# Second layer of a two-layer graph network: node stage over five pipeline steps, four picked tiles a chunk

## The chip, the cores and the metric

The kernel runs on one core of a Trainium2 chip. The metric is the device time of one execution in microseconds; the median of three runs is given. An engine's trace comes from one profiled execution.

## What is computed

12,500 nodes with 64 features each, 200,000 edges sorted by their target. Two graph layers follow one another, each with a residual sum and a layer norm:

```python
# layer 1
h_src = feat[src]
for r in range(num_rels):
    msg = msg + h_src * (etypes == r)[:, None] @ weight[r]
x = layernorm(x + segment_sum(msg, dst))
# layer 2
msg_in = concat([edge_emb, node_emb[senders], node_emb[receivers]])
h = silu(msg_in @ W1_msg + b1_msg)
edge_messages = h @ W2_msg + b2_msg
node_messages = segment_sum(edge_messages, receivers) / (1e-06 + degree)
hu = silu(concat([node_emb, node_messages]) @ W1_upd + b1_upd)
x = layernorm(x + hu @ W2_upd + b2_upd)
```

## The kernel before

Edges are taken in 196 groups of 1,024 (GE), each of 8 tiles (T) of 128. Four groups (U) make a chunk, and with chunk t.n the kernel also finishes 256 nodes, so there are 49 chunks (NC). Each engine has its own program. Both layers are software pipelines written by hand: `pipeline` calls a step function for i = 0, 1, 2, ... and `at(lag)` gives the group i - lag, so a stage with lag 3 works in step i on group i - 3. `chunk_of` gives a chunk only where the group is the first of its four. `unroll=LAP` makes a loop body of 16 steps; the first `peeled` x 16 steps and the last ones are straight-line code. Each step is written out per engine in program order, and an engine does nothing out of that order: a wait holds all that stands behind it. Semaphores (`wait_ge`, `wait_from`, `then_inc`) join the engines.

Layer 2 for a group t, by engine (the layer-1 loop has the same shape and is not touched, but for the constant BY_ENGINE):

- **POOL** (`gather_step`, line 545): an indirect DMA a tile fetches 128 rows of p_tab (the senders' projected features) into one of four buffers gat, once DVE has copied the group's indices (`put_idx`, line 844).
- In the last group of each chunk (`by_engine_2`) the last BY_2 = 3 tiles are not gathered. Their 384 rows are **picked** instead, column by column, from `columns`, the transposed table in SBUF, each with a computed address: ACT picks 56 (line 680, an activation over 64 partitions x 4 bytes) and DVE 40 (line 1059, an addition of zero bytes of iota, which lies in PSUM) in each of four steps, into picked_2. `node_values` loads the addresses from SBUF into registers, at most LOADED = 16 at a time. PE transposes the picks on top of its sums (line 1289).
- **DVE**: one-hot of the group's targets (line 385), the picks, the addition of the finished segment sums into a ring (line 1073, lag ADD = 4), the addition of products and gathered rows (line 1082, lag PRE = 2; for the last group of a chunk line 1081 copies the three picked tiles and 1082 adds five), the index copy for group t + 4.
- **ACT**: copy of the transposed one-hot (line 673), the picks, silu in place (line 686).
- **PE**: transposition of the one-hot (1274), edge products (1262, 1282), segment sums (1302).
- **SP**: loads of edges and of the near rows of q_tab, a row of pick addresses a chunk, the store of results.

The node stage of a chunk: ACT moves the ring's sums to xs (lag NODE = 10, line 693) and clears the ring (699). In the same step PE multiplies them (`node_a`, 1243) and DVE divides by the degree (`node_a`, 1025 to 1032). One step later ACT (`node_b`) applies silu (619), PE transposes, ACT copies (622), PE multiplies (1255, 1257), ACT takes squares and the root of their mean (606, 610, behind a table load). Two steps after the first DVE refines the inverse root and scales the result into fin (`node_c`, 875 to 1039), and SP stores it at lag STORE = 16.

```python
BY_1, BY_2 = 3, 3
ACT_2, DVE_2 = 56, 40
TR, PRE, SEG, ADD, NODE = 1, 2, 3, 4, 10
for e, at_ in node_values(dve, t, rows_2, ACT_2, DVE_2, ACT_2 + DVE_2, HALF_AT + COLUMNS_AT):
    ins = dve.tensor_tensor(as_bytes(picked_2[D:P, t.place // U % 2, e:e + 1]),
                            columns[D:P, bass.ds(at_, 4)], as_bytes(iota[D:P, 0:1]),
                            ALU.add)
```

Of the kernel before, what the change touches and what calls it, by code (L numbers as in the profile page):

```python
# [14 lines left out]
P = 128  # L15
# [10 lines left out]
EPS_MEAN = 1e-6  # L26
BY_1, BY_2 = 3, 3
BY_ENGINE = max(BY_1, BY_2)
ACT_1, DVE_1 = 68, 28
ACT_2, DVE_2 = 56, 40  # L30
LOADED = 16
# [47 lines left out]
def gnn_kernel(nc, x_rows, x_t, src_tab, dst_tab, type_tab, src_rows, edge_t, w_rel, w_msg1, b_msg1,  # L79
# [21 lines left out]
    with ExitStack() as ctx:  # L101
# [3 lines left out]
        def sem(name):  # L105
            return ctx.enter_context(nc.semaphore(name))
# [102 lines left out]
        picked_2 = apart_1[:, 1024:1024 + 2 * BY_2 * P].rearrange("p (s e) -> p s e", s=2)  # L209
        fin = apart_1[:, 512:512 + 2 * D].rearrange("p (b f) -> p b f", b=2)  # L210
        hu_t = apart_1[0:D1, 640:640 + 2 * P]

# [114 lines left out]
        f_fin = sem("f_fin")  # L327
        f_out = sem("f_out")

# [3 lines left out]
        MIDDLE = 8  # L333
        TR, PRE, SEG, ADD, NODE = 1, 2, 3, 4, 10
        STORE = 16
        block = ctx.enter_context(nc.Block())
# [66 lines left out]
        def _(sp):  # L403
# [69 lines left out]
            def store(t):  # L473
                sp.wait_ge(f_fin, t.n + 1)
                if isinstance(t.n, int) and t.n == NC - 1:
                    for b in range(parts):
                        first = (2 * t.n + b) * P
                        rows = min(P, N - first)
                        sp.dma_start(out[first:first + rows, :], fin[0:rows, b, :]).then_inc(f_out, 16)
                else:  # L480
                    sp.dma_start(out[chunk_cols(t), :].rearrange("(b p) f -> p b f", p=P),
                                 fin[:, :, :]).then_inc(f_out, 16)

            with sp.If(fits > 0):
                sp.wait_ge(m_zero, NC)
                sp.wait_ge(e_one, 1)
                for n in range(2):
                    load_rows(1, n, n, e_rows)

                def edge_step(at):  # L490
                    if t := at(0):
                        wait_from(sp, e_pre, t, U)
                        load_edges(e_ea[t.slot], t.slot, t.n)
                        base = sp.value_load(base_i[0:1, bass.ds(t.n, 1)], min_val=0, max_val=NP - W)
                        _, off = nc.values_load_multi_w_load_instructions(
                            goff_i[0:1, bass.ds(t.n * T, T)], engines=[sp.engine], min_val=0, max_val=W - WT,
                            skip_runtime_bounds_check_because="the branch has checked them")
                        for j in range(T):
                            sp.dma_start(q_near[j * WT:(j + 1) * WT, t.slot, j * D:(j + 1) * D],
                                         q_tab[bass.ds(base + off[j], WT), :]).then_inc(e_q[t.slot], 16)  # L500
                        if t.slot == U - 1 and (not isinstance(t.n, int) or t.round + 2 <= LOADS_2):
                            wait_from(sp, e_by_act, Turn(t.round, 0, 0, 0, 0), 2)
                            wait_from(sp, e_by_dve, Turn(t.round, 0, 0, 0, 0), 2)
                            sp.sem_inc(sp_turns, 1)
                            load_rows(1, t.round + 2, (t.place // U + 2) % U, e_rows)
                    if t := chunk_of(at(STORE)):
                        store(t)
                pipeline(sp, NG, STORE, edge_step, unroll=LAP)
                for s in range(U):
                    sp.wait_ge(e_rows[s], 16 * len(range(s, LOADS_2 + 1, U)))  # L510
            with sp.Else():
                with sp.Fori(0, NG) as g:
                    sp.wait_ge(g_pre, g + 1)
                    sp.sem_inc(sp_turns, 1)
                    sp.wait_ge(g_idx, g + NG)
                    load_edges(g_ea, 0, g)
                    sp.dma_start(dst_l[:, :], dst_tab[:, bass.ds(g * T, T)]).then_inc(g_ea, 16)
                pipeline(sp, NC, 0, lambda at: store(at(0)), 1)
            sp.wait_ge(f_out, 16 * (NC - 1 + parts))

# [70 lines left out]
        def _(act):  # L591
# [23 lines left out]

            def node_b(t):
                act.wait_ge(f_pre, 2 * (t.n + 1))
                wait_from(act, f_tr, t, 1)
                act.activation(hu[:, :, 0:D], pre_u[:, :, :], ACT.Silu).then_inc(f_hu, 1)
                act.wait_ge(f_tr, t.n + 1)  # L620
                wait_from(act, f_z, t, 1)
                act.activation(hu_t[:, :], nodes[0:D1, 0:2 * P], ACT.Copy).then_inc(f_hut, 1)
                deviation(t, 2 * P, D, f_z, f_ss, f_std, f_rstd)

# [43 lines left out]
            with act.If(fits > 0):  # L668
                def edge_step(at):
                    if t := at(TR):  # L670
                        act.wait_ge(e_tr, t.n + 1)
                        wait_from(act, e_pre, t, 2)
                        act.activation(oh_t[:, t.slot % 2, :], oh_ps[t.slot % 2], ACT.Copy).then_inc(e_oht, 1)  # L673
                    if is_picked(t := at(0)):
                        if t.slot == 0:
# [12 lines left out]
                    if t := chunk_of(at(NODE)):  # L688
# [7 lines left out]
                        if t.place == 0:  # L696
# [3 lines left out]
                                       ACT.Copy).then_inc(f_zero, 1)  # L700
                    if t := chunk_of(at(NODE + 1)):
                        node_b(t)
                pipeline(act, NG, NODE + 1, edge_step, unroll=LAP)
            with act.Else():
# [6 lines left out]
                def end(at):  # L711
                    t = at(0)
                    wait_from(act, f_mm, t, 1)
                    act.activation(xs[:, :], tabs[0:D1, chunk_cols(t)], ACT.Copy).then_inc(f_x, 1)
                    node_b(t)
                pipeline(act, NC, 0, end, 1)

        @block.vector
        def _(dve):
# [314 lines left out]

            def node_c(t):
                inverse_deviation(t, f_std, f_rstd, f_fin)
                if not (isinstance(t.n, int) and t.n == 0):
                    dve.wait_ge(f_out, t.n * 16)
                dve.tensor_tensor(fin[:, :, :], by_block(nodes[:, 2 * P:2 * P + 2 * D]),
                                  over_features(rstd[:, :]), ALU.mult).then_inc(f_fin, 1)  # L1040

            with dve.If(fits > 0):
                for s in range(U):
                    put_idx(s, s, e_idx)
                dve.memset(r[:, :, :, D:D1], 1.0)
                dve.memset(q_near[:, :, :], 0).then_inc(e_one, 1)
                starts = [None] * U

                def edge_step(at):
# [24 lines left out]
                    if t := at(PRE):  # L1074
                        dve.wait_ge(e_pre, t.n + 1)
                        dve.wait_ge(e_gat[t.slot], gathered_2(t))
                        wait_from(dve, e_seg, t, U)
                        n, more = by_pool_2(t), BY_2 if by_engine_2(t) else 0
                        ps = pre[t.slot % 2][:, :].rearrange("p (t f) -> p t f", t=T)
                        if more:  # L1080
                            dve.tensor_copy(r[:, t.slot, n:n + more, 0:D], ps[:, n:n + more, :])
                        dve.tensor_tensor(r[:, t.slot, 0:n, 0:D], ps[:, 0:n, :], gat[:, t.slot, 0:n, 0:D],  # L1082
# [3 lines left out]
                    if t := chunk_of(at(NODE)):  # L1086
                        if t.place == 0:
# [3 lines left out]
                            dve.tensor_tensor(xs[:, 0:W], ring[:, 0:W], ring[:, RING:RING + W], ALU.add)\  # L1091
                                .then_inc(f_over, 1)
                        node_a(t)
                    if t := chunk_of(at(NODE + 2)):
                        node_c(t)
                pipeline(dve, NG, NODE + 2, edge_step, unroll=LAP)
            with dve.Else():
# [15 lines left out]
                def end(at):  # L1113
                    node_a(at(0))
                    node_c(at(0))
                pipeline(dve, NC, 0, end, 1, peeled=2)

        @block.tensor
        def _(pe):
# [126 lines left out]

            def node_b(t):
                pe.wait_ge(f_hu, t.n + 1)
                for b in range(2):
                    mm = pe.transpose(nodes[:, b * P:(b + 1) * P], hu[:, b, :], ident[:, :])  # L1250
                mm.then_inc(f_tr, 1)
                pe.wait_ge(f_hut, t.n + 1)
                for b in range(2):
# [12 lines left out]
            with pe.If(fits > 0):  # L1266
# [3 lines left out]
                def edge_step(at):  # L1270
# [22 lines left out]
                    if t := at(SEG):  # L1293
# [11 lines left out]
                        mm.then_inc(e_seg, 1)  # L1305
                    if t := chunk_of(at(NODE)):
                        if t.place == 0:
                            pe.wait_ge(f_over, t.lap + 1)
                        node_a(t)
                    if t := chunk_of(at(NODE + 1)):  # L1310
                        node_b(t)
                pipeline(pe, NG, NODE + 1, edge_step, unroll=LAP)
            with pe.Else():
# [6 lines left out]
                def end(at):  # L1320
                    node_a(at(0))
                    node_b(at(0))
                pipeline(pe, NC, 0, end, 1, peeled=2)
# [45 lines left out]
```

## Time and profile before

| | |
|---|---|
| median of 3 runs | 3627.45 us (3623.62 to 3627.84) |
| the profiled execution's own time | 3623.26 us |
| its span, first to last instruction | 3621.5 us |
| layer 1, layer 2 | to about 1820 us, from about 1825 us |
| busy: PE, DVE, ACT, POOL | 65%, 64%, 81%, 74% |
| granted TensorE clock, mean | 0.662 |

Busy time leaves out register, branch, semaphore and DMA-issuing instructions, so an engine whose sequencer loads a register shows as idle, and that idle time is put down to "issue". Where successive instructions overlap, a group's busy time is less than its count by the mean of one.

### The profile page before, as it was taken

To read this page: it belongs to the slowest core of one execution; us is meant where nothing else is said; L and a number is where in the kernel's file an instruction comes from. 1 tells how busy PE (TensorE), PEld (TensorE's weight loads), DVE (VectorE), ACT (ScalarE), POOL (GpSimd) and SP (SyncE) were. 2 spreads that over 40 slices of the span, in tenths; PEclk is the share of its full clock that TensorE was granted. 3 is DMA by queue.
4 is the path that set the end of the run, shared out by engine and by line. 5 is a ranking of instruction groups with operands and counts; after the bars stand their busy time and mean duration, and the time that the engine had idled before them with its cause. 6 is when DMAs were issued, how large, how long until landed. Compare 5 with 4: busy or idle time off the path is not lost.

```text
span 3621.5 us, 90359 instructions
## 1 busy us (share of the span) xinstructions
PE 2371.7 (65%) x11637; PEld 1729.0 (48%) x11638; DVE 2303.6 (64%) x16118; ACT 2923.9 (81%) x25112; POOL 2690.9 (74%) x2855
## 2 busy tenths in 40 slices
PE   3776666666667666766756666666666676666665
PEld 2554444444445444544444545544455454445454
DVE  7777777777777777777555555555555555555552
ACT  5988888888888888888478888888888888888884
POOL 7777777777777777777667777777777777777775
PEclk8666666676766666667666666666666666666666
DMA  4111111111111111111122222222222222222221
GB/s 100 31 31 32 30 32 31 32 31 32 30 32 30 32 31 32 31 32 30 27 66 62 62 63 62 62 61 64 61 61 64 62 63 62 60 64 61 60 65 37
DMA packets 213057, 172.87 MB, mean 48 GB/s; under 512 B 141116, under 2 KB 141376, under 8 KB 212432
## 3 DMA queue, kind: packets, MB, share of 16 engines
q0 software_dynamic: 90912, 93.28, 13.5%
q1 hardware_dynamic: 121440, 74.02, 8.0%
q14 instruction: 539, 4.42, 0.4%
q10 hardware_dynamic: 144, 0.80, 0.1%
q8 instruction: 22, 0.36, 0.0%
HBM read 158.00 MB, written 9.79 MB: 46 GB/s over the span
## 4 chain that ended last, share of the span: by engine, by line
POOL 67%; issue 25%; DVE 2%; ACT 2%; PE 1%; SPq 1%; DMA 1%; POOLq 1%; DVEq 0%; ACTq 0%
POOL gat L545 67%; ACT apart L680 1%; SPq L421 1%; DVE picked L933 1%; DMA gat<-p_tab,idx 0%; DVEq L373 0%; DVE apart L1059 0%; DVE apart L865 0%; DVE agg L964 0%; PE bank L1149 0%; DMA row_tab<-onehot 0%; DVE agg L1082 0%; POOLq L558 0%; POOLq L61 0%; PE bank L1255 0%
## 5 line engine op out<-in xcount | busy, mean ns | idle before, releaser
L545 POOL DMA_INDIRECT gat<-p_tab,idx x1419 | 1339.0, 944 | 464.7 <-issue 429.0
L545 POOL DMA_INDIRECT gat<-x_rows,idx x1390 | 1311.5, 944 | 429.7 <-issue 422.1
L636 ACT ACTIVATE picked<-columns 64x4 uint8 x13056 | 1303.4, 190 | 159.4 <-issue 153.6
L680 ACT ACTIVATE apart<-columns 64x4 uint8 x10752 | 1057.6, 186 | 72.5 <-issue 68.9
L1059 DVE TENSOR_TENSOR apart<-columns,bank 64x4 uint8<-64x4 uint8 x7680 | 644.9, 191 | 261.3 <-issue 260.0
L1214 PE MATMUL bank<-onehot,apart 128*128 128x128 f32 x3126 | 647.5, 371 | 0.0
L1214 PEld LDWEIGHTS bank<-onehot,apart 128*128 128x128 f32 x3126 | 553.1, 266 | 132.1 <-issue 132.1
L1149 PE MATMUL bank<-agg,w_st 128*64 128x256 f32 x784 | 284.8, 543 | 344.7 <-DVE agg L964 344.7
L964 DVE TENSOR_TENSOR agg<-bank,agg 128x512 f32 x392 | 271.3, 692 | 314.3 <-PE bank L1214 214.2
L933 DVE TENSOR_TENSOR picked<-columns,bank 64x4 uint8<-64x4 uint8 x5376 | 401.3, 144 | 33.7 <-issue 16.6
L1149 PEld LDWEIGHTS bank<-agg,w_st 128*64 128x64 f32 x784 | 150.9, 200 | 464.0 <-DVE agg L964 353.6
L1262 PE MATMUL bank<-w_ea,agg 128*128 128x128 f32 x1564 | 344.9, 394 | 2.8 <-ACT agg L673 2.8
L1262 PEld LDWEIGHTS bank<-w_ea,agg 128*128 128x128 f32 x1564 | 329.8, 309 | 4.4 <-ACT agg L673 3.8
L1282 PE MATMUL bank<-agg 128*128 128x512 f32 x392 | 313.0, 894 | 0.0
L1209 PE MATMUL bank<-lists 1*128 1x512 bf16 x392 | 195.4, 498 | 171.4 <-DVE apart L865 153.5
L1302 PE MATMUL bank<-onehot,agg 128*65 128x16 f32 x3126 | 292.3, 238 | 0.0
L1302 PEld LDWEIGHTS bank<-onehot,agg 128*65 128x65 f32 x3126 | 272.3, 180 | 18.2
L865 DVE TENSOR_TENSOR apart<-gat,bank 128x1024 f32<-128x1024 f32 x196 | 217.9, 1112 | 81.3 <-DMA gat<-x_rows,idx 79.4
L1082 DVE TENSOR_TENSOR agg<-bank,gat 128x512 f32<-128x512 f32 x196 | 124.4, 635 | 213.0 <-DMA gat<-p_tab,idx 130.5
L385 DVE TENSOR_TENSOR onehot<-bank,key 128x1024 f32<-128x1024 f32 x196 | 237.6, 1212 | 25.4 <-issue 25.0
L1300 PEld LDWEIGHTS bank<-lists 1*65 1x65 bf16 x196 | 22.8, 116 | 410.4 <-issue 410.1
L1243 PE MATMUL bank<-w_fin,xs 65*128 65x65 f32 x196 | 54.2, 430 | 219.0 <-ACT xs L693 185.0
(142 smaller groups left out, 2176.9 us busy)
## 6 DMA issues: line engine op xcount, KB each, us to landing
agg<-edge_t SPq DMA_DIRECT2D x196, 256.0 KB
agg<-q_tab SPq DMA_DIRECT2D x1568, 4.0 KB
gat<-p_tab,idx POOLq DMA_INDIRECT x1419
gat<-x_rows,idx POOLq DMA_INDIRECT x1390, 2.5
p_tab<-p_st SPq DMA_DIRECT2D x49, 64.0 KB
q_tab<-q_st SPq DMA_DIRECT2D x49, 64.0 KB
columns<-x_t SPq DMA_DIRECT2D x1, 3125.0 KB, 28.9
new_x<-apart SPq DMA_DIRECT2D x48, 64.0 KB
```

The source lines that it names most:

```text
L385: return eng.tensor_tensor(out_ap.rearrange("p (t w) -> p t w", t=T), iota[:, 0:width].rearrange("p (a w) -> p a w", a=1).to_broadcast([P, ...
L545: pool.indirect_dma_start(to, None, table, bass.IndirectOffsetOnAxis(ap=index, axis=0))\
L636: ins = act.activation(as_bytes(picked_1[:, t.place // U % 2, e:e + 1]), columns[0:D, bass.ds(at_, 4)], ACT.Copy)
L680: ins = act.activation(as_bytes(picked_2[D:P, t.place // U % 2, e:e + 1]), columns[D:P, bass.ds(at_, 4)], ACT.Copy)
L933: ins = dve.tensor_tensor(as_bytes(picked_1[:, t.place // U % 2, e:e + 1]), columns[0:D, bass.ds(at_, 4)], as_bytes(iota[0:D, 0:1]), ALU.add)
L964: dve.tensor_tensor(win, ps, win, ALU.add).then_inc(r_acc, 1)
L1059: ins = dve.tensor_tensor(as_bytes(picked_2[D:P, t.place // U % 2, e:e + 1]), columns[D:P, bass.ds(at_, 4)], as_bytes(iota[D:P, 0:1]), ALU ...
L1149: mm = pe.matmul(mid_ps[0:D, 0:2 * P], w_st[:, k, :], cols[:, k, :], start=(k == 0), stop=(k == HR - 1 and t.place > 0))
L1214: mm = pe.matmul(to[:, :, bass.ds(at_[j], WT)], apart[:, t.slot % 2, j, :], hot.rearrange("p (k n) -> p k n", n=WT), start=False, stop=(j ...
L1262: mm = pe.matmul(ps[:, j * D:(j + 2) * D], ea[:, slot, j // 2 * P:(j // 2 + 1) * P], w_ea[:, :], start=(j == 0), stop=stop and j == T - 2)
L1282: mm = pe.matmul(pre[t.slot % 2][:, 0:n], oh_t[:, t.slot % 2, :], q_near[:, t.slot, 0:n], start=False, stop=not by_engine_2(t))
L1302: mm = pe.matmul(ps[:, bass.ds(at_[j], WT)], r[:, t.slot, j, :], hot_near(t)[:, j * WT:(j + 1) * WT], start=False, stop=(j == tiles(t) - 1))
```

## The change

Three things in the second layer:

1. BY_2 = 4: the last four tiles of a chunk are picked, 512 columns, 64 a group on ACT and 64 on DVE. POOL gathers four tiles of that group instead of five. The unused part of gat is set to zero once, and DVE adds it to the products, so the copy of the picked tiles goes.
2. The node stage is spread over five steps: ACT's xs at NODE = 11, PE's and DVE's node_a at NODE + 1, ACT's silu (ahead of its picks) and copy with PE's transposition between them at NODE + 2, PE's product and ACT's squares and root at NODE + 3, DVE's node_c at NODE + 4.
3. Results go to two buffers fin with a semaphore each; STORE = 19; DVE and SP peel two laps.

```diff
-BY_1, BY_2 = 3, 3
+BY_1, BY_2 = 3, 4
 BY_ENGINE = max(BY_1, BY_2)
-ACT_2, DVE_2 = 56, 40
+ACT_2, DVE_2 = 64, 64
...
-        fin = apart_1[:, 512:512 + 2 * D].rearrange("p (b f) -> p b f", b=2)
-        hu_t = apart_1[0:D1, 640:640 + 2 * P]
+        fin = apart_1[:, 512:512 + 4 * D].rearrange("p (s b f) -> p s b f", s=2, b=2)
+        hu_t = apart_1[0:D1, 768:768 + 2 * P]
...
-        f_out = sem("f_out")
+        f_out = sems("f_out", 2)
...
-        TR, PRE, SEG, ADD, NODE = 1, 2, 3, 4, 10
-        STORE = 16
+        TR, PRE, SEG, ADD, NODE = 1, 2, 3, 4, 11
+        STORE = 19
...
-            def node_b(t):
+            def node_hidden(t):
                 act.wait_ge(f_pre, 2 * (t.n + 1))
                 wait_from(act, f_tr, t, 1)
                 act.activation(hu[:, :, 0:D], pre_u[:, :, :], ACT.Silu).then_inc(f_hu, 1)
+
+            def node_turned(t):
                 act.wait_ge(f_tr, t.n + 1)
                 wait_from(act, f_z, t, 1)
                 act.activation(hu_t[:, :], nodes[0:D1, 0:2 * P], ACT.Copy).then_inc(f_hut, 1)
+
+            def deviation_2(t):
                 deviation(t, 2 * P, D, f_z, f_ss, f_std, f_rstd)
...
+                    if t := chunk_of(at(NODE + 2)):
+                        node_hidden(t)
                     if is_picked(t := at(0)):
...
-                    if t := chunk_of(at(NODE + 1)):
-                        node_b(t)
-                pipeline(act, NG, NODE + 1, edge_step, unroll=LAP)
+                    if t := chunk_of(at(NODE + 2)):
+                        node_turned(t)
+                    if t := chunk_of(at(NODE + 3)):
+                        deviation_2(t)
+                pipeline(act, NG, NODE + 3, edge_step, unroll=LAP)
...
+
+                dve.memset(gat[:, U - 1, T - BY_2:, 0:D], 0)
...
-                        n, more = by_pool_2(t), BY_2 if by_engine_2(t) else 0
+                        n = tiles(t)
                         ps = pre[t.slot % 2][:, :].rearrange("p (t f) -> p t f", t=T)
-                        if more:
-                            dve.tensor_copy(r[:, t.slot, n:n + more, 0:D], ps[:, n:n + more, :])
                         dve.tensor_tensor(r[:, t.slot, 0:n, 0:D], ps[:, 0:n, :], gat[:, t.slot, 0:n, 0:D],
                                           ALU.add).then_inc(e_sum, 1)
...
+                    if t := chunk_of(at(NODE + 1)):
                         node_a(t)
-                    if t := chunk_of(at(NODE + 2)):
-                        node_c(t)
-                pipeline(dve, NG, NODE + 2, edge_step, unroll=LAP)
+                    if t := chunk_of(at(NODE + 4)):
+                        node_c(t, t.lap * (LAP // U // 2) + t.place // 2)
+                pipeline(dve, NG, NODE + 4, edge_step, unroll=LAP, peeled=2)
...
-                    if t := chunk_of(at(NODE)):
+                    if t := chunk_of(at(NODE + 1)):
                         if t.place == 0:
                             pe.wait_ge(f_over, t.lap + 1)
                         node_a(t)
-                    if t := chunk_of(at(NODE + 1)):
-                        node_b(t)
-                pipeline(pe, NG, NODE + 1, edge_step, unroll=LAP)
+                    if t := chunk_of(at(NODE + 2)):
+                        node_turn(t)
+                    if t := chunk_of(at(NODE + 3)):
+                        node_z(t)
+                pipeline(pe, NG, NODE + 3, edge_step, unroll=LAP)
```

How this moves instructions, at two places. First DVE, a plain step of the second layer's loop, from the one-hot to the addition into the ring. TENSOR_LOAD is the register load of pick addresses, `apart` here is picked_2, `agg` the ring. Before:

```order
L385 TENSOR_TENSOR onehot<-bank5,dloc 128x128
L373 TENSOR_LOAD onehot
L1059 TENSOR_TENSOR apart<-columns,bank5 64x4 x16
L373 TENSOR_LOAD onehot
L1059 TENSOR_TENSOR apart<-columns,bank5 64x4 x16
L373 TENSOR_LOAD onehot
L1059 TENSOR_TENSOR apart<-columns,bank5 64x4 x8
L1073 ISA [waits e_acc,e_seg]
L1073 TENSOR_TENSOR agg<-bank0,agg 65x128
```

The same step with the change (line 1059 is 1074 there, 1073 is 1088):

```order
L385 TENSOR_TENSOR onehot<-bank5,dloc 128x128
L373 TENSOR_LOAD onehot
L1074 TENSOR_TENSOR apart<-columns,bank5 64x4 x16
L373 TENSOR_LOAD onehot
L1074 TENSOR_TENSOR apart<-columns,bank5 64x4 x16
L373 TENSOR_LOAD onehot
L1074 TENSOR_TENSOR apart<-columns,bank5 64x4 x16
L373 TENSOR_LOAD onehot
L1074 TENSOR_TENSOR apart<-columns,bank5 64x4 x16
L1088 ISA [waits e_acc,e_seg]
L1088 TENSOR_TENSOR agg<-bank0,agg 65x128
```

Three loads and 40 picks have become four loads and 64 picks, all between the one-hot and the additions.

Second ACT, where it works on a chunk's nodes. Before, behind the silu of a group (686), all in one step (`w_st` is the node's hidden value, bank4 PE's results):

```order
L686 ACTIVATE agg<-agg 128x8x64 [waits e_sum]
L619 ACTIVATE w_st<-apart 128x2x64 [waits f_tr,f_pre]
L622 ACTIVATE apart<-bank4 65x256 [waits f_z,f_tr]
L606 ACTIVATE sq,ss<-bank4 128x64 [waits f_ss,f_z]
L606 ACTIVATE sq,ss<-bank4 128x64 [waits f_ss]
L610 ACT_TABLE_LOAD [waits f_rstd]
L610 ACTIVATE std<-ss,eps 128x2 [waits f_ss]
```

With the change, two steps; the rows of picks between line 622 and line 695, and those between 680 and 695 of the next step, are cut:

```order
L622 ACTIVATE w_st<-apart 128x2x64 [waits f_tr,f_pre]
...
L695 ACTIVATE agg<-agg 128x8x64 [waits e_sum]
L627 ACTIVATE apart<-bank4 65x256 [waits f_z,f_tr]
L678 REGISTER_ALU
L680 ACTIVATE agg<-bank7 128x128 [waits e_pre,e_tr]
...
L695 ACTIVATE agg<-agg 128x8x64 [waits e_sum]
L608 REGISTER_ALU [waits f_z]
L609 ACTIVATE sq,ss<-bank4 128x64 [waits f_ss]
```

The silu, the copy and the squares, which each wait for PE's answer to the one ahead, now have the picks or a whole step of a group between them.

## Rows read from the trace of the kernel before

**Rows 1.** The page: busy time of each engine, its share, instructions.
```profile
PE 2371.7 (65%) x11637; PEld 1729.0 (48%) x11638; DVE 2303.6 (64%) x16118; ACT 2923.9 (81%) x25112; POOL 2690.9 (74%) x2855
```

**Rows 2.** The page: the chain that ended last, shares by engine.
```profile
POOL 67%; issue 25%; DVE 2%; ACT 2%; PE 1%; SPq 1%; DMA 1%; POOLq 1%; DVEq 0%; ACTq 0%
```

**Rows 3.** Groups by line and shape, 2700 to 3500 us: count, busy, mean, idle before.
```profile
L545 POOL DMA_INDIRECT gat<-p_tab,idx x641 | 604.9, 944 | 195.4 <-issue 194.2 <-DVE idx L844 1.2
L680 ACT ACTIVATE apart<-columns 64x4 uint8 x4966 | 488.5, 186 | 30.3 <-issue 28.6
...
L1082 DVE TENSOR_TENSOR agg<-bank,gat 128x512 f32<-128x512 f32 x66 | 45.4, 688 | 73.1 <-DMA gat<-p_tab,idx 49.8 <-PE bank L1282 16.7 <-issue 3.9
...
L1082 DVE TENSOR_TENSOR agg<-bank,gat 128x320 f32<-128x320 f32 x22 | 10.5, 477 | 0.0
...
L1081 DVE COPY agg<-bank 128x192 f32<-128x192 f32 x22 | 7.6, 344 | 0.0
```

**Rows 4.** Busy time by stretch: width, then PE, PEld, DVE, ACT, POOL, clock, DMA.
```profile
2700.00:3500.00 800.00, 531.09 (x2922) 397.99 (x2922) 460.79 (x4160) 667.89 (x5391) 604.83 (x641) 0.65 0.27 62
```

**Rows 5.** Waits, 2700 to 3500 us: who <- whom, total us, times, longest.
```profile
DVE apart L1059 <- issue: 120.0, 195, 1.2
...
DVE deg L1025 <- PE bank L1243: 70.5, 20, 5.0
...
DVE agg L1082 <- DMA gat<-p_tab,idx: 49.8, 25, 3.3
ACT sq L606 <- PE bank L1257: 42.0, 20, 2.1
...
ACT apart L622 <- PE bank L1250: 17.2, 22, 0.8
...
DVE agg L1082 <- PE bank L1282: 16.7, 10, 2.1
...
DVE onehot L385 <- PE bank L1302: 11.4, 13, 1.7
...
DVE deg L1025 <- issue: 4.1, 2, 2.2
DVE agg L1082 <- issue: 3.9, 6, 1.1
...
DVE agg L1082 <- PE bank L1302: 2.4, 1, 2.4
```

**Rows 6.** DVE's timeline, one step: start, length, instruction, count, idle before it.
```profile
3001.43 0.28 DVE L385 TENSOR_TENSOR onehot<-bank,dloc 128x128 f32<-128x128 f32 x1
3002.53 1.35 DVE L1059 TENSOR_TENSOR apart<-columns,bank 64x4 uint8<-64x4 uint8 x16 [0.81 <-issue]
3004.21 1.98 DVE L1059 TENSOR_TENSOR apart<-columns,bank 64x4 uint8<-64x4 uint8 x24 [0.33 <-issue]
3006.22 0.29 DVE L1073 TENSOR_TENSOR agg<-bank,agg 65x128 f32 x1
```

**Rows 7.** DVE's timeline at the jump back to the loop's start.
```profile
2393.76 0.29 DVE L385 TENSOR_TENSOR onehot<-bank,dloc 128x128 f32<-128x128 f32 x1 [3.03 <-issue]
```

**Rows 8.** DVE's timeline at the layer's first steps.
```profile
1826.27 0.23 DVE L385 TENSOR_TENSOR onehot<-bank,dloc 128x128 f32<-128x128 f32 x1
1829.43 1.35 DVE L1059 TENSOR_TENSOR apart<-columns,bank 64x4 uint8<-64x4 uint8 x16 [2.93 <-issue]
...
1835.42 1.35 DVE L1059 TENSOR_TENSOR apart<-columns,bank 64x4 uint8<-64x4 uint8 x16 [0.33 <-issue]
```

**Rows 9.** ACT's timeline, 3014 to 3021 us: a step's picks, a table load.
```profile
3014.11 5.50 ACT L680 ACTIVATE apart<-columns 64x4 uint8 x56
3019.62 1.28 ACT L686 ACT_TABLE_LOAD   x1
```

**Rows 10.** Timeline of the end: POOL's last gather, DVE's last addition of gathered rows.
```profile
3595.14 0.94 POOL L545 DMA_INDIRECT gat<-p_tab,idx  x1 [0.30 <-issue]
...
3598.05 0.36 DVE L1082 TENSOR_TENSOR agg<-bank,gat 128x192 f32<-128x192 f32 x1 [2.00 <-DMA gat<-p_tab,idx]
```

More of the change, by code:

```diff
@@ L474, in store @@
                 sp.wait_ge(f_fin, t.n + 1)
+                k = t.place % 2
                 if isinstance(t.n, int) and t.n == NC - 1:
@@ L478, in store @@
                         rows = min(P, N - first)
-                        sp.dma_start(out[first:first + rows, :], fin[0:rows, b, :]).then_inc(f_out, 16)
+                        sp.dma_start(out[first:first + rows, :], fin[0:rows, k, b, :]).then_inc(f_out[k], 16)
                 else:
                     sp.dma_start(out[chunk_cols(t), :].rearrange("(b p) f -> p b f", p=P),
-                                 fin[:, :, :]).then_inc(f_out, 16)
+                                 fin[:, k, :, :]).then_inc(f_out[k], 16)
             with sp.If(fits > 0):
@@ L507, in edge_step @@
                         store(t)
-                pipeline(sp, NG, STORE, edge_step, unroll=LAP)
+                pipeline(sp, NG, STORE, edge_step, unroll=LAP, peeled=2)
                 for s in range(U):
                     sp.wait_ge(e_rows[s], 16 * len(range(s, LOADS_2 + 1, U)))
+                for k in range(2):
+                    sp.wait_ge(f_out[k], 16 * (len(range(k, NC - 1, 2)) + (parts if k == (NC - 1) % 2 else 0)))
             with sp.Else():
@@ L518, in _ @@
                 pipeline(sp, NC, 0, lambda at: store(at(0)), 1)
-            sp.wait_ge(f_out, 16 * (NC - 1 + parts))
+                sp.wait_ge(f_out[0], 16 * (NC - 1 + parts))
         @block.gpsimd
@@ L714, in end @@
                     act.activation(xs[:, :], tabs[0:D1, chunk_cols(t)], ACT.Copy).then_inc(f_x, 1)
-                    node_b(t)
+                    node_hidden(t)
+                    node_turned(t)
+                    deviation_2(t)
                 pipeline(act, NC, 0, end, 1)
@@ L1033, in node_a, with node_c @@
                                              ALU.mult, ALU.add).then_inc(f_pre, 1)
-            def node_c(t):
+            def node_c(t, stored):
                 inverse_deviation(t, f_std, f_rstd, f_fin)
-                if not (isinstance(t.n, int) and t.n == 0):
-                    dve.wait_ge(f_out, t.n * 16)
-                dve.tensor_tensor(fin[:, :, :], by_block(nodes[:, 2 * P:2 * P + 2 * D]),
+                if not (isinstance(stored, int) and stored == 0):
+                    dve.wait_ge(f_out[t.place % 2], stored * 16)
+                dve.tensor_tensor(fin[:, t.place % 2, :, :], by_block(nodes[:, 2 * P:2 * P + 2 * D]),
                                   over_features(rstd[:, :]), ALU.mult).then_inc(f_fin, 1)
@@ L1114, in end @@
                     node_a(at(0))
-                    node_c(at(0))
+                    node_c(at(0), at(0).n)
                 pipeline(dve, NC, 0, end, 1, peeled=2)
@@ L1245, in node_a, with node_turn @@
                 mm.then_inc(f_mm, 1)
-            def node_b(t):
+            def node_turn(t):
                 pe.wait_ge(f_hu, t.n + 1)
@@ L1251, in node_b, with node_z @@
                 mm.then_inc(f_tr, 1)
+            def node_z(t):
                 pe.wait_ge(f_hut, t.n + 1)
@@ L1309, in edge_step @@
                         node_a(t)
-                    if t := chunk_of(at(NODE + 1)):
-                        node_b(t)
-                pipeline(pe, NG, NODE + 1, edge_step, unroll=LAP)
+                    if t := chunk_of(at(NODE + 2)):
[3 more added lines that the diff above has]
+                pipeline(pe, NG, NODE + 3, edge_step, unroll=LAP)
             with pe.Else():
@@ L1321, in end @@
                     node_a(at(0))
-                    node_b(at(0))
+                    node_turn(at(0))
+                    node_z(at(0))
                 pipeline(pe, NC, 0, end, 1, peeled=2)
```

## Prediction

> **What bounds the kernel now.** I read the page first: over the whole span PE, DVE, ACT and POOL are all 64% to 81% busy [rows 1], so the shares settle nothing; the chain that ended last is 67% POOL gathers and 25% issue time [rows 2]. The change touches only the second layer, from about 1825 us to the end, so the rest is read there, in its steady part from 2700 to 3500 us. The groups by line and shape [rows 3] show 641 gathers in 800 us. A chunk (four groups of 1,024 edges) has 32 tiles, 29 of them gathered by POOL, so the window holds 641 / 29 = 22.1 chunks of 36.2 us. The gathers' busy time and the idle time before them add to 800.3 us, nearly all of that idle is issue, and only 1.2 us is a wait for DVE's index copies [rows 3]: POOL never rests, and its pitch of 800 / 641 = 1.25 us a gather sets the time.
>
> **How near the others are** decides this case. ACT is busy for 667.9 us of the window [rows 4], 30.2 us a chunk. DVE is busy for 460.8 us, 20.9 us a chunk, but that is not what it needs. The waits [rows 5] divide the other 339 us: 150.8 us is for others (DMA of the gathered rows 49.8; PE 70.5, 16.7, 11.4 and 2.4), and 8.0 us of issue stands before the same two instructions (3.9 and 4.1), which I count with it. What is left, 800 - 158.8 = 641.2 us, or **29.0 us a chunk**, is DVE's own: work, its register loads (120.0 us of issue before the picks, line 1059), waits for its own results, and the jump at the end of each 16-step loop (3.03 us before line 385 [rows 7]).
>
> One step of DVE shows what the picks cost [rows 6]. After the one-hot, 0.81 us passes until the first pick, since its address register has to be loaded. Sixteen picks take 1.35 us; then 0.33 us of nothing; then 24 picks take 1.98 us. The order of DVE shows a TENSOR_LOAD ahead of every sixteen. So a batch of 16 followed by another full load costs 3004.21 - 3002.53 = 1.68 us, not 1.35: the sequencer, not the arithmetic, sets the pace.
>
> **The change, part by part.**
>
> *POOL.* 48 groups gather one tile less: 48 x 1.25 = 60 us less POOL time; its chunk falls to 28 x 1.25 = 34.9 us.
>
> *DVE picks.* Per step 40 become 64, in four full batches: 3 x 1.68 + 1.35 = 6.39 us from the first pick to the last, where it was 3.66 us (3002.53 to 3006.19). That is +2.73 us a step, **+10.9 us a chunk**. Bounds: with every gap hidden 24 picks more cost 1.98 us [rows 6], 7.9 us a chunk; should each of the loads between batches leave the full 0.81 us gap, the third and fourth batch cost 1.0 us more a step, 14.8 us a chunk. I take 10.9, since the gap of 0.33 us behind 16 picks recurs in the straight-line steps [rows 8].
>
> *DVE additions.* In the last group of a chunk the copy of three tiles (0.34 us) goes, and the addition is over 512 elements instead of 320 (688 for 477 ns [rows 3]): -0.1 us. The zeroing of the unused part of gat is done once, under 1 us.
>
> *DVE's new need* is 29.0 + 10.9 - 0.1 = **39.8 us a chunk**, more than POOL's 34.9 and more than today's 36.2. Every piece is serial on one engine, so no other engine covers it.
>
> *ACT.* 56 picks become 64 a step at 488.5 us / 4966 = 98 ns each [rows 3]: +0.8 us, +3.2 us a chunk, to 33.4 us busy; with 1.4 us of idle time before its picks (30.3 / 22.1 [rows 3]) 34.8 us. That would have been tight against POOL, but lies under DVE's 39.8.
>
> *Spreading the node stage.* ACT's waits for PE inside the stage (42.0 and 17.2 us [rows 5]) go, 2.7 us a chunk, as does DVE's wait for PE before line 1025 (70.5 us, 3.2 us a chunk). Both are idle time of engines that wait for POOL in the end, so by itself this is worth nothing now; its use would be to let ACT keep under 34.9. What is late next: ACT's silu of the node waits for DVE's node_a, which comes at the end of DVE's previous step, and the squares, the table load (1.28 us [rows 9]) and the root stand at a step's end. DVE does not wait on these for a full step of about 10 us, so they cost nothing while ACT's sum is 5 us below DVE's.
>
> *PE, SP, stores.* PE is busy 531.1 / 22.1 = 24.0 us a chunk [rows 4]; one more transposition of picks, to four from three, is far from making it a bound. Stores go to two buffers and are still issued four steps behind the result: zero, covered by the same four steps. SP's row load grows from 384 to 512 numbers of four bytes once a chunk: zero. Ahead of layer 1 the row table grows by a third, one DMA that the start waits for: 1 us.
>
> **The sum**, from the profiled execution (span 3621.5 us). DVE's first one-hot of the layer starts at 1826.27 [rows 8], +1 for the table. Then 48 chunks x 39.8 = 1910.4 us. The first steps lack the work of groups not yet there (two additions with index copies, four ring additions and a register load, three node_a and three node_c): some 13 pieces of 0.3 to 1.2 us, estimated at -10 us, against +2 for the slow first load [rows 8]. Two laps of 16 are peeled now, which with the ends spares two jumps: -6. The last pick step so ends near 3724 us. It releases the indices of group 193; 8 + 8 + 3 gathers of 1.25 us follow, 23.7 us, and 2.0 us for the rows to land (POOL's last gather ends at 3596.1, DVE goes on at 3598.05 [rows 10]). From there the end took 23.4 us; with the stage spread, the root of chunk 46 and two table loads fall behind that point: +6. Together 3724 + 23.7 + 2.0 + 29.4 = 3779 us of span, +158. The profiled execution's own time was 3623.3 us, 1.8 above its span, and 4.2 below the median of the runs (3627.45). So **3784 us**, 4.3% slower.
>
> **Rivals.**
>
> *DVE fits and POOL stays the bound (faster).* For: DVE looks 58% busy, and 7 us a chunk of it is waiting. Its price is one number, DVE's added time a step: below (34.9 - 29.0 + 0.1) / 4 = 1.5 us the gathers still decide and the 60 us are won: 3567 us. Against: 24 picks at the 1.98 us that they take in rows 6 exceed that with no gap at all. The Trainium skill, Perfetto Trace Analysis, Optimizing Scalar/DVE Operations, gives about 60 ns of overhead for a DVE instruction on SBUF; by that 24 picks cost 1.4 us and this rival would hold, and the trace disagrees with 82 ns each. Chance 0.08.
>
> *The loads between batches hide (slower by little).* If engine time alone counts, a DVE chunk is 29.0 + 7.9 - 0.1 = 36.8 us: 48 x 3.0 us less than the forecast, 3640 us. For: ACT runs its 56 picks with no gap [rows 9]; against: a DVE pick is shorter, and the 0.33 us stands there each time. The Trainium skill, Advanced Engine Details and Errata, Sequencer and Instruction Queues, says that other engine instructions can be read and queued while the sequencer works on a control instruction; by that rule the load would vanish behind the queue and this rival would hold, and the gap in rows 6 speaks against it. Chance 0.07.
>
> *ACT and DVE hold each other up (slower still).* ACT's step with the root takes some 11 us against DVE's 9 to 10; if each chunk passes 1.6 us of it on, 48 x 1.6 = 77 us more, 3861 us. For: silu waits for DVE's addition and PE's segment sums for silu; against: a step of slack in both directions. Chance 0.07.
>
> *The change not doing what it says* is excluded by the order: 28 gathers, 64 and 64 picks stand in it.
>
> **Chances.** Forecast 0.78, 0.08, 0.07, 0.07 as above. What a measurement of this kernel can tell from no change is about 0.2%, 7 us. Faster 0.08 is the first rival; same 0.03 is the part of the second that ends within those 7 us; slower is the rest, 0.78 + 0.07 + 0.04 = 0.89. The range reaches down to 3720 (a good 1.3 us a chunk cheaper than worked out, part of the gaps hidden) and up to 3840 (1.2 us dearer: longer loads, some coupling); it leaves out the first two rivals and the third, 2 in 10.
>
> **What would show it.** Right: in the steady part a chunk of some 39.8 us; DVE with almost no wait for DMA or PE, four runs of 16 picks with 0.33 us between them, more issue time before the picks; POOL gathers at the same 1.25 us pitch in runs, then waiting for DVE's index copies, some 5 us a chunk; ACT waiting for DVE's additions; the chain that ended last made of DVE and its issue time. Wrong: POOL still with issue alone before its gathers; or 64 picks in under 5.5 us; or DVE waiting for PE or ACT. The end after the last gather should be some 6 us longer.

## The result, and the profile after

The change is slower: 3750.2 us (median of 4, 3748.62 to 3753.75) against 3627.6 us, a ratio of 1.034 (95% interval 1.0322 to 1.0358). The forecast was 3784 us, its range 3720 to 3840.

The page of the changed kernel has the busy time by engine, and the chain that ended last, by engine and by line:

```profile
PE 2443.8 (65%) x11733; PEld 1800.3 (48%) x11734; DVE 2684.7 (72%) x20679; ACT 3071.7 (82%) x26648; POOL 2652.5 (71%) x2807
...
DVE 35%; POOL 34%; issue 23%; DVEq 6%; SPq 1%; PE 1%; DMA 1%; POOLq 0%; ACT 0%; ACTq 0%
POOL gat L548 34%; DVE apart L1074 26%; DVEq L373 5%; DVE agg L1095 3%; DVE agg L1088 1%; DVE onehot L385 1%; SPq L421 1%; DVE idx L857 1%; DMA row_tab<-onehot 0%; DVEq L857 0%; DVE picked L946 0%; PE bank L1163 0%; DVE step L894 0%; DVE ap
```

Against [rows 2] POOL's share of the chain has halved. What is left of it is layer 1; in layer 2 DVE's picks (L1074), the register loads ahead of them (DVEq L373) and issue time have taken its place. The busy shares would not have told: DVE rises only from 64% to 72% [rows 1].

The steady part, 2700 to 3500 us, groups by line and shape:

```profile
L548 POOL DMA_INDIRECT gat<-p_tab,idx x570 | 539.0, 946 | 264.9 <-issue 168.1 <-DVE idx L857 96.9
L689 ACT ACTIVATE apart<-columns 64x4 uint8 x5187 | 514.1, 187 | 40.9 <-issue 39.6
L1074 DVE TENSOR_TENSOR apart<-columns,bank 64x4 uint8<-64x4 uint8 x5200 | 440.6, 184 | 171.4 <-issue 170.6
...
L1095 DVE TENSOR_TENSOR agg<-bank,gat 128x512 f32<-128x512 f32 x81 | 55.0, 679 | 1.2 <-issue 1.0
```

570 gathers at 28 a chunk are 20.4 chunks, **39.3 us each** (here and below, a window's gathers by those of a chunk), where it was 36.2. POOL waits 96.9 us for DVE's index copies, which was 1.2 [rows 3]; DVE's addition, which waited 49.8 us for gathered rows and 16.7 for PE, now waits for nobody. DVE's largest idle time is issue before its picks, 171 us for 120 [rows 5]. One step of DVE shows it (the timeline, as [rows 6]):

```profile
3005.14 0.29 DVE L385 TENSOR_TENSOR onehot<-bank,dloc 128x128 f32<-128x128 f32 x1
3006.32 1.35 DVE L1074 TENSOR_TENSOR apart<-columns,bank 64x4 uint8<-64x4 uint8 x16 [0.88 <-issue]
3008.00 1.35 DVE L1074 TENSOR_TENSOR apart<-columns,bank 64x4 uint8<-64x4 uint8 x16 [0.33 <-issue]
3009.68 1.35 DVE L1074 TENSOR_TENSOR apart<-columns,bank 64x4 uint8<-64x4 uint8 x16 [0.33 <-issue]
3011.37 1.35 DVE L1074 TENSOR_TENSOR apart<-columns,bank 64x4 uint8<-64x4 uint8 x16 [0.34 <-issue]
3012.73 0.29 DVE L1088 TENSOR_TENSOR agg<-bank,agg 65x128 f32 x1
...
3013.90 0.29 DVE L385 TENSOR_TENSOR onehot<-bank,dloc 128x128 f32<-128x128 f32 x1
```

The four runs of 16 stand 1.68 us apart and take 6.4 us from first to last. Some steps have a gap of 0.6 to 0.7 us among them; the mean over the window is 6.6 us, where 40 picks took 3.8 before. A plain step is 8.76 us long; four such with the node work and the jump make the chunk.

### The profile page after: what moved, and what is told of

Same layout as the page of the kernel before. It is cut to its first block, busy times and chain, and to the rows that moved or that the text cites. A ratio compares the mean times of both kernels' runs of the same rounds, so it can differ in the third digit from the quotient of the medians.

```text
span 3748.4 us, 96647 instructions
## 1 busy us (share of the span) xinstructions
PE 2443.8 (65%) x11733; PEld 1800.3 (48%) x11734; DVE 2684.7 (72%) x20679; ACT 3071.7 (82%) x26648; POOL 2652.5 (71%) x2807
## 4 chain that ended last, share of the span: by engine, by line
DVE 35%; POOL 34%; issue 23%; DVEq 6%; SPq 1%; PE 1%; DMA 1%; POOLq 0%; ACT 0%; ACTq 0%
POOL gat L548 34%; DVE apart L1074 26%; DVEq L373 5%; DVE agg L1095 3%; DVE agg L1088 1%; DVE onehot L385 1%; SPq L421 1%; DVE idx L857 1%; DMA row_tab<-onehot 0%; DVEq L857 0%; DVE picked L946 0%; PE bank L1163 0%; DVE step L894 0%; DVE apart L1045 0%; DVE step L891 0%
## 5 line engine op out<-in xcount | busy, mean ns | idle before, releaser
L548 POOL DMA_INDIRECT gat<-p_tab,idx x1371 | 1296.4, 946 | 620.8 <-issue 401.7
L1074 DVE TENSOR_TENSOR apart<-columns,bank 64x4 uint8<-64x4 uint8 x12288 | 1040.7, 185 | 399.4 <-issue 397.5
L689 ACT ACTIVATE apart<-columns 64x4 uint8 x12288 | 1217.5, 187 | 99.4 <-issue 96.1
L1228 PE MATMUL bank<-onehot,apart 128*128 128x128 f32 x3126 | 629.4, 364 | 0.0
L1316 PE MATMUL bank<-lists 1*65 1x128 bf16 x196 | 50.8, 259 | 606.1 <-ACT agg L695 590.4
L1278 PE MATMUL bank<-w_ea,agg 128*128 128x128 f32 x1564 | 366.6, 412 | 3.3 <-ACT agg L680 2.4
L1298 PE MATMUL bank<-agg 128*128 128x512 f32 x392 | 339.6, 966 | 0.0
L1318 PE MATMUL bank<-onehot,agg 128*65 128x16 f32 x3126 | 337.4, 255 | 0.0
L1318 PEld LDWEIGHTS bank<-onehot,agg 128*65 128x65 f32 x3126 | 316.9, 205 | 19.4
L695 ACT ACTIVATE agg<-agg 128x512 f32<-128x512 f32 x196 | 123.1, 628 | 142.2 <-DVE agg L1095 141.4
```

The lines of the kernel that those rows point to most:

```text
L548: pool.indirect_dma_start(to, None, table, bass.IndirectOffsetOnAxis(ap=index, axis=0))\
L689: ins = act.activation(as_bytes(picked_2[D:P, t.place // U % 2, e:e + 1]), columns[D:P, bass.ds(at_, 4)], ACT.Copy)
L1228: mm = pe.matmul(to[:, :, bass.ds(at_[j], WT)], apart[:, t.slot % 2, j, :], hot.rearrange("p (k n) -> p k n", n=WT), start=False, stop=(j ...
L1278: mm = pe.matmul(ps[:, j * D:(j + 2) * D], ea[:, slot, j // 2 * P:(j // 2 + 1) * P], w_ea[:, :], start=(j == 0), stop=stop and j == T - 2)
L1298: mm = pe.matmul(pre[t.slot % 2][:, 0:n], oh_t[:, t.slot % 2, :], q_near[:, t.slot, 0:n], start=False, stop=not by_engine_2(t))
L1318: mm = pe.matmul(ps[:, bass.ds(at_[j], WT)], r[:, t.slot, j, :], hot_near(t)[:, j * WT:(j + 1) * WT], start=False, stop=(j == tiles(t) - 1))
```

## Experiments

**Theory:** the chunk is the largest of three needs, POOL's 34.9 us, ACT's 34 to 35 and DVE's, and DVE's is set by its sequencer, which loads addresses 16 at a time before it can hand over picks. **Rivals:** the spread node stage or the deeper pipeline is the loss; ACT and DVE hold each other up whatever the count; the engine's own time for 64 picks decides. Each ratio is to the kernel before on the same chip.

**1. The spreading alone** (`x1`).

```diff
-BY_1, BY_2 = 3, 4
+BY_1, BY_2 = 3, 3
-ACT_2, DVE_2 = 64, 64
+ACT_2, DVE_2 = 56, 40
```

> The change with three picked tiles again, 56 columns a group on ACT and 40 on DVE: only the node stage spread, the two result buffers and the addition over the zeroed tiles are left. Theory (DVE's 24 more picks a step are the loss, and the spreading takes away waits of engines that wait for POOL anyway): POOL stays the bound at 36.2 us a chunk, 3628 us within 0.3%; the layer starts at 1826 us as before. Rival (the spreading or the deeper pipeline is itself the loss): 3670 to 3750 us, a chunk of 37 to 39 us.

Measured 3628.6 us, ratio 1.0014 (1.0005 to 1.0024), 642 gathers in the steady part: 36.1 us a chunk. The spreading costs at most a quarter of a percent and gains nothing here. The rival that it is the loss falls.

**2. Four tiles without the spreading** (`x2`): the kernel before with two constants changed.

```diff
-BY_1, BY_2 = 3, 3
+BY_1, BY_2 = 3, 4
-ACT_2, DVE_2 = 56, 40
+ACT_2, DVE_2 = 64, 64
```

> The kernel before with BY_2 = 4 and 64 and 64 picks, its node stage in two steps as before, and the copy of the picked tiles kept. Theory: DVE needs the same as with the whole change plus its old waits for PE in the stage (line 1025, 3.2 us a chunk) and the copy: as the DVE now has no slack, part of these waits counts; 3750 to 3880 us, 39.5 to 42 us a chunk. Rival (the spreading is the loss, or costs nothing and gives nothing): 3700 us or less, or the same 3750 us to 0.2%.

Measured 3861.8 us, 1.0654 (1.0636 to 1.0672); 540 gathers, 41.5 us a chunk. So the spreading, worth nothing in run 1, is worth almost 3% here. (Of the 112 us between the two, some 11 are an estimate for DVE's second straight-line lap, which this run lacks: four chunks at the 2.7 us of run 6. The copy of the picked tiles, kept here, is 0.1 us a chunk.) The waits of its steady part (who, for whom, total, times, longest) show where:

```profile
POOL gat L545 <- DVE idx L844: 135.7, 62, 4.2
...
ACT sq L606 <- PE bank L1257: 39.8, 19, 2.1
DVE deg L1025 <- PE bank L1243: 37.6, 19, 2.2
```

DVE, with nothing to spare, still waits 37.6 us (1.9 us a chunk) for PE in the node stage; with the change this row is gone. That is most of the 2.2 us by which the chunk is longer.

**3. DVE's extra picks left out** (`x3`). The last 24 of DVE's 64 columns are not computed; all else is the change.

```diff
-for e, at_ in node_values(dve, t, rows_2, ACT_2, DVE_2, ACT_2 + DVE_2, HALF_AT + COLUMNS_AT):
+for e, at_ in node_values(dve, t, rows_2, ACT_2, DVE_2 - 24, ACT_2 + DVE_2, HALF_AT + COLUMNS_AT):
```

> The change with only the first 40 of DVE's 64 picks in each step; the other 24 columns are left out of the computation. Everything else, ACT's 64 picks and the 28 gathers of a chunk among it, stays. Theory: DVE's need falls from 39.4 to about 29 us a chunk, and POOL (34.9 us) or ACT (about 35) decides: 35.0 to 35.6 us a chunk, 3565 to 3600 us. Rival (ACT and DVE hold each other up, whatever the number of picks on DVE): above 37 us a chunk, over 3660 us.

Measured 3574.8 us, 0.9864 (0.9848 to 0.9881). The groups of its steady part:

```profile
L548 POOL DMA_INDIRECT gat<-p_tab,idx x641 | 606.4, 946 | 195.5 <-issue 193.7 <-DVE idx L857 1.8
L689 ACT ACTIVATE apart<-columns 64x4 uint8 x5849 | 581.4, 188 | 24.1 <-issue 20.7
```

641 gathers, 34.9 us a chunk, and POOL waits for issue alone: POOL is the bound again. The 24 picks a step, with the load of their addresses, cost at least 175 us, more than the whole loss of 123. Without them the fourth tile and the spreading gain 48 us of the 60 that the gathers are worth; the layer starts 6.4 us later here than in the kernel before. ACT with all its 64 picks kept pace.

**4. The same without the spreading** (`x7`): run 2 with DVE's 24 picks left out.

> The kernel before with four picked tiles, 64 picks on ACT and only the first 40 of DVE's 64; the other 24 columns are left out of the computation. The node stage is the old one. Against the same with the new stage (3574.8 us) it tells what the spreading is worth where DVE is not the bound. Theory (ACT's waits for PE in the old stage, 2.7 us a chunk, and 0.8 us of register load behind each, now stand on ACT's path, whose own need is about 34.5 us): 36.5 to 38.5 us a chunk, 3640 to 3740 us. Rival (they are hidden as in the kernel before): 3570 to 3590 us.

Measured 3745.1 us, 1.0325 (1.0308 to 1.0342); 568 gathers, 39.4 us a chunk, so 170 us above run 3. Its ACT is busy for 679 us of 800 and waits:

```profile
ACT sq L606 <- PE bank L1257: 44.1, 21, 2.1
ACT apart L680 <- issue: 28.1, 57, 1.0
...
ACT agg L673 <- PE bank L1274: 17.9, 19, 1.0
ACT apart L622 <- PE bank L1250: 14.8, 19, 0.8
ACT agg L673 <- PE bank L1282: 7.2, 5, 1.6
```

679 + 84 for PE + 28 of issue is 791 of 800 us: ACT is the bound, through waits for PE of 4.1 us a chunk. What I expected (36.5 to 38.5 us a chunk, 3640 to 3740 us) was low, since the 25.1 us of waits for PE ahead of line 673, of which run 3 with the new stage has none, were not in it. Four picked tiles need the spreading for ACT's sake.

**5. Sixteen picks, then other work** (`x4`). DVE issues its batches with its other work between them; nothing is left out. Its step, with `picks(t)` a generator that yields behind each batch:

```diff
+batches = picks(at(0)) if is_picked(at(0)) else iter(())
+next(batches, None)
 window_onehot(dve, hot_near(t), dloc_of(t.n), WT).then_inc(e_hot, 1)
-for e, at_ in node_values(dve, t, rows_2, ACT_2, DVE_2, ACT_2 + DVE_2, HALF_AT + COLUMNS_AT):
...
+next(batches, None)
 dve.tensor_tensor(win, seg[t.slot % 2][0:D1, 0:W], win, ALU.add).then_inc(e_acc, 1)
+next(batches, None)
 dve.tensor_tensor(r[:, t.slot, 0:n, 0:D], ps[:, 0:n, :], gat[:, t.slot, 0:n, 0:D],
                   ALU.add).then_inc(e_sum, 1)
+for _ in batches: pass
 dve.wait_ge(e_sum, t.n + 1)
 put_idx(t.n + U, t.slot, e_idx)
```

> The whole change, but DVE issues its four batches of 16 picks with its other work between them: batch, one-hot, batch, ring addition, batch, addition of the gathered rows, batch, index copy. All work is done. Theory (a register load of 1.1 us ahead of each batch keeps the sequencer busy while the engine runs dry for 0.33 us, and 0.9 us at a step's start): the other instructions fill those gaps, a plain step falls from 8.9 to about 7.5 us, DVE's need to 33 to 35 us a chunk, and the chunk to 35 to 36 us: 3570 to 3615 us, below the kernel before. Rival (it is the engine's own time for 64 picks that decides): as the change, 3735 to 3760 us.

Measured 3626.8 us, 1.0012 (1.0003 to 1.0022): 123 us below the change with the same work, so the engine's own time is not what decides. But 609 gathers are 36.8 us a chunk, not the 35 to 36 expected, and the time is above the expected 3570 to 3615 us. Its timeline:

```profile
3005.59 0.29 DVE L1097 TENSOR_TENSOR agg<-bank,agg 65x128 f32 x1
3006.14 1.35 DVE L1071 TENSOR_TENSOR apart<-columns,bank 64x4 uint8<-64x4 uint8 x16 [0.26 <-issue]
3007.50 0.69 DVE L1105 TENSOR_TENSOR agg<-bank,gat 128x512 f32<-128x512 f32 x1
3008.22 1.35 DVE L1071 TENSOR_TENSOR apart<-columns,bank 64x4 uint8<-64x4 uint8 x16
3009.58 0.17 DVE L857 COPY idx<-src_i 128x8 int32 x1
```

The gap behind the addition over 512 elements is gone, behind the shorter ring addition 0.26 us are left, so the batches are still paced by the sequencer. A plain step took 7.6 us, as expected; the two steps of this chunk with node work took 10.0 and 10.4, and a chunk also bears its share of the jump.

**6. Straight-line code** (`x5`), and **7. both** (`x6`). Run 6 is the change and run 7 is the woven order of run 5, each with this one edit for DVE's second layer:

```diff
-pipeline(dve, NG, NODE + 4, edge_step, unroll=LAP, peeled=2)
+pipeline(dve, NG, NODE + 4, edge_step, unroll=LAP, peeled=11)
```

> The whole change with DVE's second-layer program peeled to 11 of 12 laps, so nearly all its steps are straight-line code with constant addresses and constant wait values; the work is the same. Theory (in the loop DVE's sequencer also spends time on register arithmetic for addresses and waits, and 3 us at each jump): the trace of the change has 36.2 to 36.9 us a chunk in its two peeled laps against 39.4 in the loop, so 2.8 us x 36 chunks go: 3640 to 3660 us. Rival (only the jump counts, 3.2 us a lap): 3715 to 3730 us. Rival (the peeled chunks are short only because the pipeline fills): 3745 us or more.

> The woven order of DVE and the peeling together, all work done. Theory: DVE's need falls under POOL's 35.0 us a chunk (the woven kernel's straight-line chunks took 34.6 to 36.4 us), so the kernel ends with the one that leaves 24 picks out: 3565 to 3595 us, 1 to 1.5% below the kernel before. Rival (ACT, with 94.7% busy in that kernel, holds a complete one back): 3600 to 3625 us.

Run 6: 3639.5 us, 1.0032 (1.002 to 1.0043); 611 gathers, 36.7 us a chunk. It is 111 us below the change, where the nine jumps of the loop (2.8 to 3.2 us of idle time each) can account for some 27. A plain step:

```profile
3012.53 0.28 DVE L385 TENSOR_TENSOR onehot<-bank,dloc 128x128 f32<-128x128 f32 x1
3013.61 1.34 DVE L1074 TENSOR_TENSOR apart<-columns,bank 64x4 uint8<-64x4 uint8 x16 [0.80 <-issue]
...
3020.95 0.17 DVE L857 COPY idx<-src_i 128x8 int32<-128x8 int32 x1
3021.03 0.28 DVE L385 TENSOR_TENSOR onehot<-bank,dloc 128x128 f32<-128x128 f32 x1
```

8.50 us where the looped step took 8.76; the batches are as far apart, the rest of the step is shorter. The expected value, 3640 to 3660 us, was met at its lower end.

Run 7: **3577.7 us, 0.9862 (0.9845 to 0.9878)**, the complete computation at the time of run 3. Its POOL:

```profile
L548 POOL DMA_INDIRECT gat<-p_tab,idx x640 | 605.0, 945 | 195.2 <-issue 195.2
```

35.0 us a chunk, and not one wait for DVE. This version beats both kernels: 50 us below the kernel before, 172 below the change.

**8. Another split** (`x8`): 72 picks on ACT, 56 on DVE.

```diff
-ACT_2, DVE_2 = 64, 64
+ACT_2, DVE_2 = 72, 56
```

> The whole change with 72 picks a group on ACT and 56 on DVE. Theory: DVE's batches are 16, 16, 16, 8, 0.6 us less a step, 39.4 - 2.5 = 36.9 us a chunk; ACT needs 8 x 98 ns x 4 = 3.2 us more, about 38 us a chunk, and is the bound: 3680 to 3710 us. Rival (ACT and DVE wait for each other when both are near the limit): 3720 us or more.

Measured 3693.8 us, 1.0181 (1.0164 to 1.0198); 589 gathers, 38.0 us a chunk: as worked out, with ACT busy for 757 of 800 us. From ACT's 38.0 here and DVE's 36.9 as worked out, moving a pick to DVE takes 0.39 us a chunk from ACT (4 x 98 ns) and adds 0.3 to DVE ((39.3 - 36.9) / 8), so the best split between them would need some 37.4 us, an estimate: still above 36.2.

**9. Batches of 8** (`x9`) **and of 32** (`x10`), by a last argument for DVE's `node_values` that takes the place of LOADED = 16 (here for 32; run 9 has 8).

```diff
-node_values(dve, t, rows_2, ACT_2, DVE_2, ACT_2 + DVE_2, HALF_AT + COLUMNS_AT)
+node_values(dve, t, rows_2, ACT_2, DVE_2, ACT_2 + DVE_2, HALF_AT + COLUMNS_AT, 32)
```

> The whole change, but DVE loads the addresses of its layer-2 picks 8 at a time, eight batches a step. Theory (a load takes 0.6 us for 8 registers and 1.1 us for 16, as the trace's DVE instructions at line 373 show, and the sequencer then hands over a pick in about 37 ns): a batch of 8 takes the sequencer 0.9 us, 64 picks 7.1 to 7.3 us from first to last instead of 6.4, and the first pick comes 0.5 us earlier: +0.2 to 0.4 us a step, 40.2 to 41 us a chunk, 3785 to 3825 us. Rival (a load costs the same 1.1 us whatever its size): 64 picks take about 11 us, a chunk 55 us or more, over 4400 us.

> The whole change, but DVE loads 32 addresses at a time, two batches a step. Theory as before, and picks wait in a queue of about eight ahead of the engine, so that the second load can start only when the 24th pick has begun: a load of about 2.1 us, a first batch of 1.8 + 2.1 = 3.9 us, the second 2.5: 6.4 us from first to last pick as now, and 1.0 us more ahead of the first: 43 to 44 us a chunk, 3910 to 3960 us. Rival (no such limit, the sequencer hands 32 picks over in 1.2 us): 5.8 us from first to last, 41 us a chunk, 3810 to 3840 us.

Batches of 8: 3801.6 us, 1.0481 (1.0461 to 1.0502). Batches of 32: 3920.0 us, 1.0804 (1.0783 to 1.0825). Both times lie within what the theory gave; run 10's chunk, from 526 gathers 42.6 us, is a little under the 43 to 44 expected. DVE's timeline, 8 first, then 32:

```profile
3008.77 0.71 DVE L1074 TENSOR_TENSOR apart<-columns,bank 64x4 uint8<-64x4 uint8 x8 [0.19 <-issue]
3009.68 0.71 DVE L1074 TENSOR_TENSOR apart<-columns,bank 64x4 uint8<-64x4 uint8 x8 [0.19 <-issue]
```

```profile
3009.83 2.62 DVE L1074 TENSOR_TENSOR apart<-columns,bank 64x4 uint8<-64x4 uint8 x32 [2.18 <-issue]
3013.67 2.62 DVE L1074 TENSOR_TENSOR apart<-columns,bank 64x4 uint8<-64x4 uint8 x32 [1.23 <-issue]
```

A batch of 8 comes round in 0.91 us, of 16 in 1.68, of 32 in 3.84. For 8 and 16 that is the load (0.60 and 1.10 us) and 36 to 39 ns for each pick that the sequencer hands over after it. A load's length grows with its registers, so a bigger batch needs a longer cover. For 32 the trace shows where the cover ends: the second load begins at 3011.5, 1.7 us behind the first pick. Inside a batch the picks start 75 ns apart, so 22 or 23 had started then and nine or ten of the 32 were still waiting. The Trainium skill, Advanced Engine Details and Errata, Sequencer and Instruction Queues, gives VectorE a queue of 8 instructions. By that depth a load is covered by about 8 x 75 ns = 0.6 us of waiting picks and by the last pick's own 0.2 to 0.3 us, an estimate; this leaves 0.2 to 0.3 us of the load of 16 and 1.2 to 1.3 us of the load of 32, and the gaps of 0.33 and 1.23 us agree with it. The gap of 0.19 us behind 8 picks is not the queue's: the load of 8 is short enough, and the sequencer's 0.91 us set the pace.

## Why the prediction was right, and where it missed

- **The bound and the sign.** DVE was to take over at 39.8 us a chunk from POOL's 34.9; the trace has 39.3, and run 3 shows the other half, 34.9 with DVE out of the way.
- **The price of the picks**, +2.73 us a step from 3 x 1.68 + 1.35: 6.4 us from first to last in the step shown, as worked out from the one 0.33 us gap in [rows 6]. Over the window it is +2.8 us a step, since some gaps are longer; both lie well between the two bounds.
- **DVE's own 29.0 us** were a little too many. From the start of the ninth chunk's picks (2121.3) to the last index copy of a step with picks (3692.3) the 40 looped chunks took 1571 us, where 40 x 39.8 is 1592: 21 us too many, 0.5 a chunk. The picks cannot be the cause, as they took slightly more than forecast. Run 3's waits, reckoned in the same way (149.3 us for others, the issue ahead of the addition counted with them), leave 28.4 us a chunk for the same 40 picks. So some of the issue time that I counted as DVE's own was slack behind a wait; which, no run takes apart.
- **The step that missed** is "The first steps lack the work of groups not yet there ... -10 us". The first eight chunks are straight-line code, and I gave them the looped price. From the first one-hot (1834.90) to the start of the ninth chunk's picks (2121.3) took 286 us, where the forecast has 8 x 39.8 - 8 - 6 = 304, the -6 being the two jumps that peeling spares: 18 us too many. I had counted a loop's cost as its jump alone; run 6 puts it at 2.7 us a chunk, of which the jump is 0.8.
- **The start of the layer** was mis-sized the other way: DVE's first one-hot came 8.6 us later than before, not 1. The chain of waits at the kernel's start shows more than half of it. The row table, which grew by a third, arrived at 50.5 us, before at 45.6; 3.0 of these 4.9 us are the DMA's own length, the rest is a later start:

```profile
38.72 11.76 DMA row_tab<-onehot
```

It took 8.73 us before; the two kernels with three picked tiles have 8.73 and 8.78, all with four 11.3 to 11.8. Some 3 us more are a pitch in layer 1 of 1.251 for 1.249 us a gather (946 for 944 ns), whose cause stays open; run 5 has 944 ns with the same table.
- **The end** came out close: from the last index copy of a step with picks (3692.3) to the last addition of gathered rows (3719.8) 27.5 us, where 25.7 were forecast, and 28.6 us from there, where 29.4 were.
- **The sum.** +8 at the start, -18 and -21 in the chunks and +1 at the end put the span about 31 us below the forecast, so two misses of one sign were made smaller by one of the other. The other 3 us: the 4.2 us added for the distance from the profiled execution to the median were not there this time, and 3779 + 1.8 + 4.2 is 3785, not 3784.
- **The spreading** "is worth nothing now; its use would be to let ACT keep under 34.9": runs 1, 3 and 4 show both halves, 0.1% alone and 170 us where ACT has to keep up. That DVE, once it is the bound, needs the spreading too (run 2, almost 3%) is in the sum, which leaves DVE's wait for PE out, but is not said.
- **The rivals.** That DVE fits under POOL fell: the picks added 2.8 us a step, where 1.5 was the limit. Its figure of 1.4 us for 24 picks took an overhead for the whole of an instruction, and that for operands in SBUF, while one operand of a pick lies in PSUM; at the 75 ns between picks inside a batch it would be 1.8 us. That the load hides behind the queue fell with the three gaps of 0.33 us between the four batches; that ACT and DVE hold each other up fell with run 3 and with run 8, which came out at the need worked out for ACT alone.

## What to carry to other kernels

An engine's need is the stretch of time less its waits for others, not its busy time: DVE looked 58% busy in the window before and had room for a fifth more (29.0 us to 34.9), which 60% more picks did not fit. Where small instructions take their addresses from registers, count the loads, put other work of that engine between the batches, and compare the looped step with a straight-line one. A change that removes waits of an engine with slack measures as nothing by itself and can still be what makes the next change possible: test the two together.

## What the runs showed of the hardware

- A load of registers from SBUF on DVE took 0.60, 1.10 and 2.10 us for 8, 16 and 32 registers, so about 0.1 us and 62 ns a register.
- In a loop of 16 steps DVE stood idle for 2.8 to 3.2 us at each jump and lost about 2 us a chunk besides, against the same steps without one. The Trainium skill, Runtime: NRT & Kernel Launch, Instruction fetch mechanics, says that a taken branch out of the present window of instructions forces a fetch before execution goes on; the idle time of some 3 us at the jump agrees with it, though no run here shows the fetch itself, and what the other 2 us are no run here takes apart.
